# FFN matmuls planned per tile pair, one-tile products at 128 columns, constants made elsewhere

## The chip, the core and the metric

The kernel runs on one core of one Trainium2 chip. The metric is the device time of one execution in microseconds (us). Four engines compute side by side, each with its own instruction queue worked off in order: TensorE (PE, with its weight loads shown as PEld), VectorE (DVE), ScalarE (ACT) and GpSimd (POOL). SyncE (SP) issues DMAs; ACT can issue them too. Engines wait for one another through semaphores.

## The reference

The input x has 2 sequences of 1024 steps with 128 features. With LN for a layer norm without weights:

```
x = x + 0.5 * FFN(LN(x))
x = x + RNN(LN(x))
x = x + 0.5 * FFN(LN(x))
```

FFN is a mixture of experts: a shared one and 8 routed ones, each silu(x Wg) * (x Wu), taken through Wd, with 352 hidden features. A softmax router picks two of the eight for each token and weighs them. RNN is two layers, each with a weighted layer norm, a projection to a gate u and a candidate v, and a recurrence over all 1024 steps:

```
h = sigmoid(u) * tanh(v + h Wh + bh) + (1 - sigmoid(u)) * h
y = h Wout + bout
```

with a residual around each layer. Both FFNs use the same weights.

## The kernel before, in words

**Tiles and windows.** A tile is 64 steps of both sequences, 128 tokens; there are 16. Time is laid out by hand in windows of 64 slots. One slot is one step of the recurrence for both layers; layer 1 runs 76 steps (LAG) behind layer 0. Windows go from -2 to 18, and in each, every engine's program runs over k from 0 to 127, two half slots to a slot. The first step of the recurrence stands in slot 15 of window 0 and the last, 1100 steps later, in slot 26 of window 17. Windows -2 and -1 hold the start.

**A step of the recurrence.** PE makes three matmuls of 2 columns for each layer (L1027, zb from hist), ACT one tanh each (L670, into feed), DVE one scan each (L865, into hist) and one copy of the states for both (L891, feed).

**The FFN beside it.** Every tile goes through the first FFN (half "a") and, four windows later, through the second (half "b"). A pair n holds both at once: half a of tile n+1 and half b of tile n-3, in columns 0 to 127 and 128 to 255 of the same buffers. Pairs go from -1 to 18. Pairs 3 to 14 have two tiles; -1 to 2 have only a, and 15 to 18 only b.

**A job** is one chunk (of three) of one expert (of nine) for a pair, so 27 jobs a pair. It has six products: gate and up, each as three fp16 passes (gate_or_up, L981, into gu), then a silu on ACT (L681), a multiply on DVE for each half (multiply, L842, into hidden), and a down product on PE for each half in fp32 (down, L1003, into dn; each is two instructions in the trace). After the third chunk ACT weighs the result by the router's weight (weigh, L652) and POOL adds it up (accumulate, L538). gu, hidden, silu and dn have two buffers each. Products of job j wait until the multiplies of job j-2 are done.

**The plan.** plan() deals 270 units to the 64 slots of a window, ten to a job, in proportion to the room that other PE work (TAKEN) leaves. It is the same for all pairs and starts at FIRST_SLOT = -8, 8 slots before the pair's window. A job's units 4 to 9 are its products; its down products stand at units 20 and 22 from its start, two jobs later. Weighings keep away from slots in which ACT has a silu or other work.

**Columns.** wide() says which pairs are computed over all 256 columns though only one half is live: pairs 0 to 2, 15, 16 and five of the nine experts of 17. For these down makes both halves, too. The unused half holds zeros that POOL sets once (token_consts).

**Input of the FFN.** For each tile and half, ffn_input and route normalise, transpose, split into high and low fp16 and run the router: logits on PE and ACT (L641), top logit on DVE, exponentials on POOL (L504), and on to the weights comb (L523). AT_FFN gives the half slots. in_1 and drive_in do the same for layer 0 of the recurrence: statistics at half slot 1, then POOL's variance (L490), the projections, the gate.

**The start.** SP issues the loads in this order: x, the router's weights, the experts' weights, then the recurrent weights and nine small vectors, all twelve of these on one semaphore (w_loaded). Expert weights are split into high parts on ACT (split_high, L605) and low parts on DVE (split_low, L833), each placed at the start of an earlier job. The constants of the recurrence are made in window -1:
- POOL waits for all twelve loads at k = 0 and then makes hist, factors, feed; four coefficient tables (gate_consts, L478) at k = 24 to 72; the zeros at 88.
- At k = 108 ACT makes the high parts of the recurrent weights (recurrent_high), DVE the biases, a scaled weight and the low parts (biases, L701 to L722), and PE waits for all constants (L1013 to L1015).

The program prints the functions here:

## Time and profile before

| what | value |
|---|---|
| median of 3 runs | 988.9 us (988.72 to 989.84) |
| the profiled execution's own time | 989.57 us |
| its span, first to last instruction | 987.5 us |
| busy of the span: PE, PEld | 94%, 77% |
| busy of the span: DVE, ACT, POOL | 79%, 54%, 37% |
| mean granted TensorE clock | 0.99 of 2.4 GHz |
| critical chain, share by engine | PE 77%, DVE 11%, issue 5%, ACT 4% |
| products, down products, recurrence on PE (L981, L1003, L1027) | 427.2 + 287.6, 392.8, 341.5 + 271.6 us busy |

The busy time of matmuls overlaps, as they are pipelined and their ends are modelled; a busy PE is not one at its peak. A line of the form "x2" merges instructions, and the releaser in brackets is what ended the idle time before the line. The granted clock has two levels, 1.0 (2.4 GHz) and 0.5 (1.2 GHz); means lie between.

### The profile page before, as it was taken

The numbers are of one execution on the slowest core, as the hardware profiler recorded it, in microseconds if no ns is written. First come the engines' busy times: TensorE is split into PE (matmuls) and PEld (weight loads), VectorE is DVE, ScalarE is ACT, GpSimd is POOL, SyncE is SP. The second block draws the span as 40 slices with busy tenths as digits, with TensorE's granted clock in tenths as the row PEclk, the third lists the DMA queues.
The fourth block names the chain that finished last, engine by engine and source line by source line (L and its number), as shares of the span: only waits on it lengthen the run. The fifth ranks groups of instructions, "written<-read, shape, count | busy, mean of one in ns | idle before, by whom it ended". The sixth has DMA issues, their size and how long they took to land.

```text
span 987.5 us, 35948 instructions
## 1 busy us (share of the span) xinstructions
PE 931.7 (94%) x11796; PEld 757.0 (77%) x11796; DVE 775.4 (79%) x4842; ACT 537.4 (54%) x3074; POOL 366.8 (37%) x869
## 2 busy tenths in 40 slices
PE   3599999999999999999999999999999999999998
PEld 3587778777787878788777778787878788887776
DVE  3646778888898989888888889898989887876553
ACT  3433445456565655565656566565656565544344
POOL 2622222434434353526253434344343424121232
PEclk9799999999999999999999999999999999999999
DMA  8000000000000000000000000000000000000000
GB/s 238 6 1 4 2 6 2 6 2 3 8 3 8 2 8 2 8 2 9 3 2 8 2 8 2 8 3 8 3 7 3 5 3 4 3 6 2 5 2 6
DMA packets 12297, 10.18 MB, mean 10 GB/s; under 512 B 2032, under 2 KB 11088, under 8 KB 12112
## 3 DMA queue, kind: packets, MB, share of 16 engines
q1 hardware_dynamic: 12112, 7.89, 2.8%
q8 instruction: 94, 1.54, 0.6%
q14 instruction: 91, 0.75, 0.2%
HBM read 6.84 MB, written 1.05 MB: 8 GB/s over the span
## 4 chain that ended last, share of the span: by engine, by line
PE 77%; DVE 11%; issue 5%; ACT 4%; SPq 2%; POOL 1%; DMA 0%; DVEq 0%; POOLq 0%; ACTq 0%
PE gu L981 30%; PE dn L1003 23%; PE zb L1027 21%; DVE hist L865 7%; ACT feed L670 4%; DVE feed L891 2%; DVE hidden L842 1%; PE zb L912 1%; PE zb L918 1%; SPq L415 1%; PE zb L931 1%; DMA bo<-b_out 0%; SPq L428 0%; DVE st_fa L797 0%; PE zb L945 0%
## 5 line engine op out<-in xcount | busy, mean ns | idle before, releaser
L670 ACT ACTIVATE feed<-zb 128x4 f32<-128x4 f32 x2048 | 286.5, 178 | 391.9 <-PE zb L1027 386.4
L981 PE MATMUL gu<-xs,w_hi 128*128 128x256 f16 (+3 forms) x2160 | 427.2, 269 | 10.3 <-DVE w_lo L833 4.9
L865 DVE TENSOR_TENSOR_SCAN hist<-coef,feed 128x24 f16<-128x24 f32 x2048 | 341.5, 204 | 120.4 <-ACT feed L670 73.0
L1003 PE MATMUL dn<-wd,hidden 128*128 128x128 f32 (+1 forms) x2028 | 392.8, 290 | 12.0 <-DVE hidden L842 9.6
L1027 PE MATMUL zb<-hist,wh_hi 128*128 128x2 f16 x4096 | 341.5, 169 | 22.8 <-DVE hist L865 10.8
L1027 PEld LDWEIGHTS zb<-hist,wh_hi 128*128 128x128 f16 x4096 | 259.4, 96 | 134.5 <-DVE hist L865 95.3
L1003 PEld LDWEIGHTS dn<-wd,hidden 128*128 128x128 f32 (+1 forms) x2028 | 293.1, 191 | 54.8 <-DVE hidden L842 33.2
L981 PE MATMUL gu<-xs,w_lo 128*128 128x256 f16 (+3 forms) x1080 | 287.6, 269 | 0.0
L1027 PE MATMUL zb<-hist,wh_lo 128*128 128x2 f16 x2048 | 271.6, 164 | 0.0
L842 DVE SCALAR_TENSOR_TENSOR hidden<-gu,silu 128x128 f32<-128x128 f32 (+1 forms) x864 | 237.5, 275 | 41.9 <-ACT silu L681 41.5
L891 DVE TENSOR_TENSOR feed<-hist 128x16 f32<-128x16 f16 (+1 forms) x1099 | 202.7, 184 | 30.9 <-issue 1.8
L981 PEld LDWEIGHTS gu<-xs,w_hi 128*128 128x128 f16 (+1 forms) x2160 | 191.2, 106 | 21.1 <-issue 9.1
L1027 PEld LDWEIGHTS zb<-hist,wh_lo 128*128 128x128 f16 x2048 | 197.2, 99 | 2.2
L681 ACT ACTIVATE silu<-gu 128x256 f32<-128x256 f32 (+1 forms) x540 | 180.3, 334 | 32.9 <-PE gu L981 32.2
L538 POOL TENSOR_TENSOR acc_a<-weighted_a,acc_a 128x128 f32<-128x128 f32 x128 | 60.5, 473 | 229.1 <-ACT weighted_a L652 229.0
L538 POOL TENSOR_TENSOR acc_b<-weighted_b,acc_b 128x128 f32<-128x128 f32 x128 | 60.0, 469 | 161.3 <-ACT weighted_b L652 161.3
L981 PEld LDWEIGHTS gu<-xs,w_lo 128*128 128x128 f16 (+1 forms) x1080 | 114.8, 106 | 5.0
L743 DVE RECIPROCAL coef<-coef 128x16 f32<-128x16 f32 x256 | 60.0, 235 | 0.0
L652 ACT ACTIVATE weighted_a<-dn,comb_a 128x128 f32<-128x128 f32 x128 | 47.0, 367 | 9.5 <-POOL acc_a L538 7.6
L652 ACT ACTIVATE weighted_b<-dn,comb_b 128x128 f32<-128x128 f32 x128 | 46.9, 366 | 1.5 <-PE dn L1003 1.5
L504 POOL TENSOR_TENSOR rt_exps_b<-euler,rt_shifted_b 128x8 f32<-128x8 f32 x16 | 26.9, 1681 | 1.3
L504 POOL TENSOR_TENSOR rt_exps_a<-euler,rt_shifted_a 128x8 f32<-128x8 f32 x16 | 26.8, 1676 | 1.3
(129 smaller groups left out, 541.5 us busy)
## 6 DMA issues: line engine op xcount, KB each, us to landing
w<-expert_gate SPq DMA_DIRECT2D x4, 352.0 KB, 6.5
w<-expert_up SPq DMA_DIRECT2D x4, 352.0 KB, 7.2
x<-x SPq DMA_DIRECT2D x32, 32.0 KB, 2.1
wd<-expert_down SPq DMA_DIRECT2D x4, 256.0 KB, 6.4
out<-acc_b SPq DMA_DIRECT2D x32, 32.0 KB, 1.8
wd<-expert_down SPq DMA_DIRECT2D x2, 192.0 KB, 7.7
wi<-w_in SPq DMA_DIRECT2D x1, 256.0 KB, 6.7
w<-shared_gate SPq DMA_DIRECT2D x1, 176.0 KB, 2.5
```

Of the source, the lines that this page charges most:

```text
L504: pool.tensor_tensor(r["exps"][:], euler[:], r["shifted"][:], ALU.pow).then_inc(stg.sem["pool"], 1)
L538: pool.tensor_tensor(acc[:], weighted[h][:], so_far[:], ALU.add).then_inc(acc_done[h], 1)
L652: act.activation(weighted[h][:], dn[win.parity(w + e)][:, cols[h]], ACT.Copy, scale=weight).then_inc(weighted_ready[h], 1)
L670: act.activation(c_slots, z.unsqueeze(2).to_broadcast([P, SEQS, 2]), ACT.Tanh, scale=1.0 / Z_SCALE).then_inc(c_ready[l], 1)
L681: act.activation(silu[win.parity(w + j)][0:n, c], gu[win.parity(w + j)][0:n, 0, c], ACT.Silu, scale=UNSCALE).then_inc(silu_ready, 1)
L743: dve.reciprocal(coef[l][q][:, part, INVERSE], coef[l][q][:, part, GATE]).then_inc(stg.sem["dve"], 1)
L842: dve.scalar_tensor_tensor(out=hidden[win.parity(w + j)][0:n, c], in0=gu[win.parity(w + j)][0:n, 1, c], scalar=UNSCALE, in1=silu[win.parit ...
L865: dve.tensor_tensor_scan(out=hist[:, place(g, l):place(g, l) + STATE], data0=at_step(coef[l][d % 2], t), data1=feed[g % 2][:, l].rearrange ...
L891: dve.tensor_tensor(h_slots, states(g, on, HI), states(g, on, LO), ALU.add)\
L981: mm = pe.matmul(dst, part[g][:, r], src[:, low, c], start=(g == 0 and p == 0), stop=(p == last), skip_group_check=True)
L1003: mm = pe.matmul(dn[win.parity(w + e)][:, cols[h]], hidden[win.parity(w + j)][0:n, cols[h]], wd[0:n, j, :], start=(ch == 0 and h == first) ...
L1027: mm = pe.matmul(z, wh16[w][:, l, :], hist[:, place(g - 1, l) + slot:place(g - 1, l) + STATE:SLOTS], start=False, stop=(n == 2), skip_grou ...
```

## The change

- The plan is dealt for each pair on its own (deal, span_of). Most pairs go from slot -10 to 54 of their window. Pair 0 goes from 2 to 54, pair 16 from -10 to 41, pair 17 from -21 to 25 and pair 18 from -23 to 31.
- Down products stand 30 and 32 units after their job's start, three jobs behind (BEHIND), and hidden has three buffers.
- wide() is gone: a pair with one tile computes its own 128 columns, and down makes that half alone. The zeros are gone with it.
- Weighings keep away from busy slots only for pairs 3 to 15.
- The nine small loads go from SP to ACT, as ACT's first work after a Silu of one column (warm), on a semaphore of their own (small_loaded). The three recurrent weights stay on SP.
- POOL makes the recurrence's constants and the first coefficient table at once, and the other three tables in window 0 at k = 44, 60 and 80.
- DVE makes the biases in window -1 at k = 2, the scaled weight in window 0 at k = 4 (scale_in) and the low parts at k = 12 (recurrent_low); ACT the high parts in window 0 at k = 2. PE's wait for all constants in window -1 is gone; PE waits for the biases and the scaled weight before the projection, and for the rest before the first step.
- The first weight split stands at half slots 97 (ACT) and 104 (DVE) of window -2.

The diff, cut to its core:

```diff
+LATER_CONSTS = (44, 60, 80)
...
-FIRST_SLOT = -8
+FIRST_SPLIT = {LEAD_HI: -2 * HALVES + 97, LEAD_LO: -2 * HALVES + 104}
+BEHIND = 3
+SPAN = (-10, 54)
+SECOND_SPAN = (2, 54)
+END_SPANS = ((-10, 41), (-21, 25), (-23, 31))
...
+        warm = sb("warm", [P, 1])
...
-        hidden = [sb(f"hidden{q}", [P, 2 * TOK]) for q in range(2)]
+        hidden = [sb(f"hidden{q}", [P, 2 * TOK]) for q in range(BEHIND)]
...
+        small_loaded = sem("small_loaded")
-        POOL_CONSTS = 5 + 2 + SLOTS + 6 + 4 + 4
-        DVE_CONSTS = 13
+        SMALL_LOADS = 3 + 3 * LAYERS
+        RECURRENT_CONSTS = 5 + 2 + SLOTS + 6
+        BIAS_CONSTS, DVE_CONSTS = 10, 13
...
-            slots, slot, left = [], FIRST_SLOT, room[FIRST_SLOT % STEPS] * share
-            slots += [slot + STEPS for slot in slots[:20]]
-            downs = dict(a=[max(slots[10 * j + 20], made[j] + 1) for j in range(JOBS)],
-                         b=[max(slots[10 * j + 22], made[j] + 2) for j in range(JOBS)])
-            busy = set(ACT_BUSY) | {slot % STEPS for slot in made}
...
+        def span_of(n):
+            if n == 0:
+                return SECOND_SPAN
+            return END_SPANS[n - TILES] if n >= TILES else SPAN
+        def deal(n):
+            first, end = span_of(n)
+            room = [ROOM - TAKEN.get(slot % STEPS, 0) for slot in range(first, end + STEPS)]
+            share = 10 * JOBS / sum(room[:end - first])
+            slots, slot, left = [], 0, room[0] * share
+            while len(slots) < 10 * (JOBS + BEHIND):
                 while left < 0.5:
                     slot += 1
+                    left += room[slot] * share
+                slots.append(n * STEPS + first + slot)
                 left -= 1
+            return slots
+        def plan():
+            products, silus, multiplies = {}, {}, {h: {} for h in "ab"}
+            downs, weighs = {h: {} for h in "ab"}, {h: {} for h in "ab"}
+            units = {n: deal(n) for n in range(-1, TILES + 3)}
+            busy = {units[n][10 * j + 9] + 1 for n in units for j in range(JOBS)}
+            for n, slots in units.items():
+                for j in range(JOBS):
+                    for p in range(6):
+                        products.setdefault(slots[10 * j + 4 + p], {}).setdefault((n, j), []).append(p)
+                    made = slots[10 * j + 9] + 1
+                    silus.setdefault(2 * made, []).append((n, j))
+                    down = dict(a=slots[10 * (j + BEHIND)], b=slots[10 * (j + BEHIND) + 2])
+                    for m, h in enumerate("ab"):
+                        multiplies[h].setdefault(2 * made + 1 + m, []).append((n, j))
+                        downs[h].setdefault(2 * down[h] + 1, []).append((n, j))
+                    if j % CHUNKS == CHUNKS - 1:
+                        slot = down["b"]
+                        for h in "ab":
+                            slot += 1
+                            while 3 <= n < TILES and (slot in busy or slot % STEPS in ACT_BUSY):
+                                slot += 1
+                            busy.add(slot)
+                            weighs[h].setdefault(2 * slot, []).append((n, j))
+            accumulates = {h: {at + 1: jobs for at, jobs in weighs[h].items()} for h in "ab"}
+            return products, silus, multiplies, downs, weighs, accumulates
+        product_slots, silu_at, multiply_at, down_at, weigh_at, accumulate_at = plan()
+        first_products = sorted((slot, j) for slot, jobs in product_slots.items() for n, j in jobs if n == -1)
+        begin = [2 * next(slot for slot, i in first_products if i == j) for j in range(JOBS)]
...
-                    if begin[max(e * CHUNKS - lead, 0)] == k + (win.static + 1) * HALVES:
+            for e in range(FFNS):
+                if (FIRST_SPLIT[lead] if e == 0 else begin[e * CHUNKS - lead]) == win.static * HALVES + k:
-        def wide(win, w, e):
-            n = win.static + w
-            return 0 <= n <= TILES or n == TILES + 1 and e < FFNS // 2 + 1
...
-            sp.dma_start(lng[:], ln_g).then_inc(w_loaded, 16)
-            sp.dma_start(lnb[:], ln_b).then_inc(w_loaded, 16)
-            sp.dma_start(bu[:], b_in).then_inc(w_loaded, 16)
-            for l in range(LAYERS):
-                sp.dma_start(bv_all[:, l, :], b_vh[l, :].partition_broadcast(P)).then_inc(w_loaded, 16)
-                sp.dma_start(bh_all[:, l, :], b_h_row[l, :].partition_broadcast(P)).then_inc(w_loaded, 16)
-                sp.dma_start(bo[:, l, :], b_out[l, :].partition_broadcast(P)).then_inc(w_loaded, 16)
...
-                l, q = divmod(n, 2)
+                q, l = divmod(n, 2)
-            def token_consts():
-                for q in range(2):
-                    pool.memset(hidden[q][:, cols["b"]], 0.0).then_inc(consts_pool, 1)
-                    pool.memset(xs[q][:, :, cols["b"]], 0.0).then_inc(consts_pool, 1)
+            recurrent_consts()
+            gate_consts(0)
...
+                    if win.static == 0:
+                        pool.wait_ge(small_loaded, 16 * SMALL_LOADS)
...
-                    if win.static == -1:
-                        if k == 0:
-                            pool.wait_ge(w_loaded, 16 * 12)
-                            recurrent_consts()
-                        if k in (24, 40, 56, 72):
-                            gate_consts((24, 40, 56, 72).index(k))
-                        if k == 88:
-                            token_consts()
+                    if win.static == 0 and k in LATER_CONSTS:
+                        gate_consts(1 + LATER_CONSTS.index(k))
...
+            act.wait_ge(consts_pool, 2)
+            act.activation(warm[:], minus_half[:], ACT.Silu)
+            act.dma_start(lng[:], ln_g).then_inc(small_loaded, 16)
+            act.dma_start(lnb[:], ln_b).then_inc(small_loaded, 16)
+            act.dma_start(bu[:], b_in).then_inc(small_loaded, 16)
+            for l in range(LAYERS):
+                act.dma_start(bv_all[:, l, :], b_vh[l, :].partition_broadcast(P)).then_inc(small_loaded, 16)
+                act.dma_start(bh_all[:, l, :], b_h_row[l, :].partition_broadcast(P)).then_inc(small_loaded, 16)
+                act.dma_start(bo[:, l, :], b_out[l, :].partition_broadcast(P)).then_inc(small_loaded, 16)
...
-                act.wait_ge(w_loaded, 16 * 12)
+                act.wait_ge(w_loaded, 16 * 3)
...
+                    if win.static == 0:
+                        act.wait_ge(small_loaded, 16 * SMALL_LOADS)
+                    if win.static == 0:
+                        act.wait_ge(consts_dve, BIAS_CONSTS)
...
-                if win.static == 0:
-                    act.wait_ge(consts_dve, DVE_CONSTS)
-                    if win.static == -1 and k == HALVES - 20:
+                    if win.static == 0 and k == 2:
...
-                dve.wait_ge(w_loaded, 16 * 12)
+                dve.wait_ge(small_loaded, 16 * SMALL_LOADS)
...
+            def scale_in():
+                dve.wait_ge(w_loaded, 16 * 3)
+            def recurrent_low():
...
+                        if win.tile(d) < 2 and n == 0:
+                            dve.wait_ge(consts_pool, RECURRENT_CONSTS + 2 * win.tile(d) + l + 1)
...
-                dve.scalar_tensor_tensor(out=hidden[win.parity(w + j)][0:n, c], in0=gu[win.parity(w + j)][0:n, 1, c],
+                dve.scalar_tensor_tensor(out=hidden[j % BEHIND][0:n, c], in0=gu[win.parity(w + j)][0:n, 1, c],
...
-                    if win.static == -1 and k == HALVES - 20:
+                    if win.static == -1 and k == 2:
+                    if win.static == 0 and k == 4:
+                        scale_in()
+                    if win.static == 0 and k == 12:
+                        recurrent_low()
...
+                    if win.static == 0:
+                        pe.wait_ge(consts_dve, BIAS_CONSTS + 1)
...
-                c = slice(0, 2 * TOK) if wide(win, w, e) else span(on)
+                c = span(on)
...
-                first, last = ("a", "b") if wide(win, w, e) else (on[0][0], on[-1][0])
+                first, last = on[0][0], on[-1][0]
...
-                mm = pe.matmul(dn[win.parity(w + e)][:, cols[h]], hidden[win.parity(w + j)][0:n, cols[h]],
+                mm = pe.matmul(dn[win.parity(w + e)][:, cols[h]], hidden[j % BEHIND][0:n, cols[h]],
...
-                    if win.static == -1 and k == HALVES - 20:
-                        pe.wait_ge(w_loaded, 16 * 12)
-                        pe.wait_ge(consts_dve, DVE_CONSTS)
-                        pe.wait_ge(consts_pool, POOL_CONSTS)
...
+                                if g == 0:
+                                    pe.wait_ge(consts_dve, DVE_CONSTS)
+                                    pe.wait_ge(consts_pool, RECURRENT_CONSTS)
```

## Rows read from the trace of the kernel before

**Rows 1.** Page, part 1: busy us (share) xinstructions.

```profile
PE 931.7 (94%) x11796; PEld 757.0 (77%) x11796; DVE 775.4 (79%) x4842; ACT 537.4 (54%) x3074; POOL 366.8 (37%) x869
```

**Rows 2.** Busy time by stretch (length, busy of each engine, PEclk, DMA).

```profile
49.30:53.50 4.20, 4.15 (x23) 3.49 (x24) 1.25 (x9) 0.92 (x3) 1.26 (x5) 0.50 0.01 4
...
99.70:150.00 50.30, 48.60 (x596) 37.70 (x594) 37.51 (x231) 23.39 (x147) 13.08 (x31) 1.00 0.01 4
150.00:201.70 51.70, 50.57 (x680) 41.18 (x679) 42.25 (x273) 26.70 (x176) 18.27 (x43) 1.00 0.01 4
201.70:833.10 631.40, 614.36 (x8135) 501.07 (x8133) 547.90 (x3539) 378.52 (x2206) 262.86 (x612) 1.00 0.02 5
833.10:883.40 50.30, 49.13 (x678) 41.60 (x676) 39.82 (x259) 26.20 (x174) 13.30 (x31) 1.00 0.01 4
883.40:931.80 48.40, 46.82 (x522) 36.36 (x521) 31.63 (x197) 20.42 (x120) 10.22 (x24) 1.00 0.01 3
...
951.30:987.50 36.20, 31.02 (x331) 26.55 (x328) 13.64 (x53) 15.27 (x58) 11.70 (x27) 0.97 0.02 5
```

**Rows 3.** Timeline, DVE: start us, us, engine, line, what [idle before <-releaser].

```profile
44.95 0.16 DVE L701 TENSOR_SCALAR half_bu<-bu 128x2 f32<-128x2 f32 x1
...
48.30 0.29 DVE L718 TENSOR_SCALAR wi<-wi 128x256 f32<-128x256 f32 x1
...
63.19 0.21 DVE L865 TENSOR_TENSOR_SCAN hist<-coef,feed 128x24 f16<-128x24 f32 x1 [0.56 <-ACT feed L670]
...
347.09 0.31 DVE L865 TENSOR_TENSOR_SCAN hist<-coef,feed 128x24 f16<-128x24 f32 x2
...
347.99 0.31 DVE L865 TENSOR_TENSOR_SCAN hist<-coef,feed 128x24 f16<-128x24 f32 x2
...
951.09 0.21 DVE L865 TENSOR_TENSOR_SCAN hist<-coef,feed 128x24 f16<-128x24 f32 x1 [0.33 <-ACT feed L670]
...
956.10 0.28 DVE L806 SCALAR_TENSOR_TENSOR xs<-fT_b,xs 128x128 f16<-128x128 f32 x1
```

**Rows 4.** Timeline, PE.

```profile
14.97 0.31 PE L981 MATMUL gu<-xs,w_lo 128*128 128x128 f16 x1
...
16.07 0.22 PE L981 MATMUL gu<-xs,w_lo 128*128 128x128 f16 x1
...
28.65 0.80 PE L1003 MATMUL dn<-wd,hidden 96*128 96x128 f32 x2 [7.44 <-DVE hidden L842]
...
49.35 0.42 PE L981 MATMUL gu<-xs,w_hi 128*96 128x128 f16 x2 [3.71 <-issue]
```

**Rows 5.** Timeline, POOL.

```profile
25.49 0.17 POOL L465 MEMSET hist<- 128x24 f16 x2 [10.31 <-DMA bo<-b_out]
...
27.89 1.47 POOL L478 COPY coef<-factors 128x1536 f32<-128x1536 f32 x1
...
55.87 0.23 POOL L490 TENSOR_SCALAR ve_x<-mv_x 128x1 f32<-128x1 f32 x1 [0.85 <-DVE mv_x L753]
...
962.77 0.20 POOL L523 TENSOR_TENSOR comb_b<-rt_first_b,rt_second_b 128x8 f32<-128x8 f32 x1
```

**Rows 6.** Timeline, ACT.

```profile
956.40 0.18 ACT L641 ACTIVATE rt_logits_b<-zb 128x8 f32<-128x8 f32 x1
...
966.15 0.27 ACT L652 ACTIVATE weighted_b<-dn 128x128 f32<-128x128 f32 x1
...
983.71 0.37 ACT L652 ACTIVATE weighted_b<-dn,comb_b 128x128 f32<-128x128 f32 x1 [0.90 <-PE dn L1003]
```

**Rows 7.** Chain that ended last, 930 to 987.6 us: start us, us, what.

```profile
952.39 0.34 PE gu L981 x6
```

**Rows 8.** Waits, 201.7 to 833.1 us: us in total, times, longest.

```profile
PEld dn L1003 <- DVE hidden L842: 20.3, 83, 0.3
...
PE dn L1003 <- DVE hidden L842: 0.2, 1, 0.2
```

**Rows 9.** Timeline, PEld.

```profile
347.19 0.30 PEld L1003 LDWEIGHTS dn<-wd,hidden 128*128 128x128 f32 x2 [0.24 <-DVE hidden L842]
```

More of the change, by code:

```diff
@@ L288, in h_count @@
             return min(max(g - l * LAG, 0), T)
-        def plan():
-            room = [ROOM - TAKEN.get(slot, 0) for slot in range(STEPS)]
-            share = 10 * JOBS / sum(room)
-            slots, slot, left = [], FIRST_SLOT, room[FIRST_SLOT % STEPS] * share
-            for unit in range(10 * JOBS):
+        def span_of(n):
[8 more added lines that the diff above has]
+            while len(slots) < 10 * (JOBS + BEHIND):
@@ L297, in plan @@
                 while left < 0.5:
                     slot += 1
-                    left += room[slot % STEPS] * share
-                slots.append(slot)
+                    left += room[slot] * share
+                slots.append(n * STEPS + first + slot)
                 left -= 1
-            slots += [slot + STEPS for slot in slots[:20]]
-            products = [slots[10 * j + 4:10 * j + 10] for j in range(JOBS)]
-            made = [slots[-1] + 1 for slots in products]
-            downs = dict(a=[max(slots[10 * j + 20], made[j] + 1) for j in range(JOBS)],
-                         b=[max(slots[10 * j + 22], made[j] + 2) for j in range(JOBS)])
@@ L307, in plan @@
-            busy = set(ACT_BUSY) | {slot % STEPS for slot in made}
-            weighs = {h: [None] * JOBS for h in "ab"}
-            for j in range(CHUNKS - 1, JOBS, CHUNKS):
-                slot = downs["b"][j]
-                for h in "ab":
-                    slot += 1
-                    while slot % STEPS in busy:
-                        slot += 1
-                    busy.add(slot % STEPS)
-                    weighs[h][j] = slot
-            return products, made, downs, weighs
-        product_slots, silu_slots, down_slots, weigh_slots = plan()
@@ L352, in wide @@
-        def wide(win, w, e):
-            n = win.static + w
-            return 0 <= n <= TILES or n == TILES + 1 and e < FFNS // 2 + 1
+            if k % 2 == 0:
+                for (n, j), passes in product_slots.get(win.static * STEPS + k // 2, {}).items():
+                    w = n - win.static
+                    for g in range(2):
+                        if halves(win, w) and [p for p in passes if p // 3 == g]:
+                            yield j, w, halves(win, w), g, [p % 3 for p in passes if p // 3 == g]
@@ L357, in halves @@
+        def splits_at(win, k, lead):
+            for e in range(FFNS):
+                if (FIRST_SPLIT[lead] if e == 0 else begin[e * CHUNKS - lead]) == win.static * HALVES + k:
+                    yield e
         def halves(win, w):
```

23 lines of the change are left out of this document (3 added, 20 removed).

## The prediction

> **What bounds the kernel now.** I read the page's first part, then the busy time by stretch, then the timelines of single engines. TensorE is busy for 94% of the span [rows 1], but that busy time is modelled, so I went by the length of a slot, one step of the recurrence. The stretches are cut at layer 0's scan in slot 0 of a window, so each of windows 1 to 16 is 64 slots long [rows 2]. Its last 26 slots run from 931.8 us to the scan at 951.09 us [rows 2, 3]: 0.742 us a slot, one layer alone. This is the chain matmul, tanh, scan, matmul with nothing in its way, a floor no FFN work can lower. Window 0 stands on it too, with its single layer: its first scan is at 63.19 us, 49 slots later it is 99.7 us, 0.745 us a slot [rows 2, 3]. The twelve windows with two tiles take 631.4 us for 768 slots, 0.822 us a slot [rows 2]. The one-tile windows 1, 2 and 15 take 50.3, 51.7 and 50.3 us, window 16 takes 48.4 us, where 64 floors are 47.5 us [rows 2].
>
> So there are four places: the start before the first scan (63.2 us), one-tile windows just above the floor, two-tile windows 0.08 us a slot above it, and the tail of 36.2 us behind the last scan [rows 2, 3].
>
> **The start.** POOL sits 10.31 us in its wait for all twelve loads, accumulates nothing, and PE stands 7.44 us; later PE stands 3.71 us at the wait for the constants [rows 4, 5]. After the second stall TensorE's granted clock was 0.50, the 1.2 GHz level, for 4.2 us [rows 2], which loses up to another 2.1 us. The change takes away both waits on PE and POOL. What it puts in their place:
> - ACT issues nine loads before its first work. No row shows an ACT issue. Between nothing and the full delay, I let the first products start 0.7 us earlier than now: the first weight split moves ahead of DVE's wait for the router's exponentials, but ACT is late itself.
> - DVE makes the biases in slot 1 of window -1. They took from 44.95 to 48.30 us, 3.4 us [rows 3]. Queued behind them are the multiplies, and for those PE waits, with two gu buffers: about one job (0.9 us) is covered, so 2.5 us stay. If DVE has slack there, nothing; at worst 3.4 us.
> - POOL's memsets and its first copy of 1.47 us [rows 5] lie where POOL waits for tile 0 anyway. The other three copies go into window 0; by the time POOL is next needed they are done, but DVE may be slowed beside them: between 0 and 3 x 1.47 us, and I take 0.5 us.
> - SP loses nine issues; nobody waits behind them at that time. ACT's one-column Silu at the very start brings its table load forward, from a place where ACT waited for PE anyway: nothing.
>
> Pace: from 28.65 to 45.6 us (49.35 less 3.71) PE went through 16 jobs (a job is one chunk of one expert) in 17.0 us [rows 4], of which up to 2.2 us were half clock: 0.9 us a job. PE stopped at 21.2 us (28.65 less 7.44) with job 9 done. In the new order that point is 21.2 - 0.7 + 2.5 = 23.0 us; 17 more jobs end at 38.3 us. Then something else is late: the router of tile 1, whose logits are copied beside job 25, at about 36.3 us. In the tail the way from the logits to comb took from 956.40 to 962.77 plus 0.2 us, 6.6 us [rows 5, 6], which gives 42.9 us. Behind comb on POOL stands the variance of tile 0; from there to the first scan it took 55.87 to 63.19 us, 7.3 us [rows 3, 5], and I take off 1 us because PE has half the columns between. First scan at 49.3 us: **13.9 us gained**. Bounds: 9 us (ACT and biases at their worst) to 18 us (biases hidden).
>
> **One-tile windows.** The six products of a job at 128 columns took 0.34 us [rows 7], and one of two down products goes. That halves PE's work beside the chain. Over the floor these windows have 2.8 + 4.2 + 2.8 + 0.9 = 10.7 us [rows 2]. In window 0 the same columns cost nothing with one layer, so it is the meeting of two layers with products that costs. But DVE is a rival for it: in window 2 it is busy 42.25 of 51.7 us [rows 2], and its work is not reduced. And the weighings of these pairs no longer keep away from silu slots; each takes 0.37 us of ACT [rows 6] and can stand before a tanh. Between 0 and 10.7 us I take half, **5.5 us**. The products at 57 ns each (0.34 / 6) are read from the row. The Trainium skill ("TensorE: Matmul & The Clock Gate", section "Back-to-back issue gap") gives about 81 ns for a 128-column matmul in a stream with weight loads, and by that figure this term would be nearer 3 us (an estimate). This trace disagrees, and the measurement decides.
>
> **Two-tile windows.** The same number of instructions; what changes is that a down product stands three jobs behind and not two. Weight loads of down products waited for DVE's hidden 83 times there, 20.3 us in all [rows 8]. One of them: the load at 347.19 us had waited 0.24 us, and the slot from 347.09 to 347.99 us took 0.90 us [rows 3, 9], 0.15 us over the floor. A wait in a slot that has room costs nothing, and one in a full slot costs about those 0.15 us: 83 x 0.15 = **12.5 us**. With hidden three deep, a down product comes a whole job after its multiply, so the wait should be gone. Bounds: 0 (PE fills the same slot with other work; the plan now begins two slots earlier and deals jobs to other slots) to 20.3 us.
>
> **The tail.** Pair 18's weighings run from 966.15 to 983.71 us, 8 experts in 17.6 us, 0.73 us a job [rows 6]. Its first one needs three jobs and two of lag, so its products began at about 962.2 us. Its input was finished at 956.4 us (956.10 plus 0.28) [rows 3]; until 962.2 us PE worked off pair 17. The new plan ends pair 17's products at slot 24 of window 17, two slots before the last scan. So pair 18 begins at about 955.9 us, half a microsecond earlier than its input is ready now, as nothing stands between: 6.3 us. In return PE has little to do between 952 and 955.9 us. The clock stood at 1.2 GHz after the 3.71 us stall [rows 2, 4]; if it falls here too, up to 2.1 us go. I take 0.8 us off: **5.5 us gained**, bounds 3.5 to 7 us.
>
> **Sum.** 13.9 - 0.5 + 5.5 + 12.5 + 5.5 = 36.9 us off the profiled execution's 989.57 us (span 987.5 us) gives 952.7 us. The median of the runs is 0.67 us below the profiled one: 952.0 us.
>
> **Rivals.**
> 1. The waits on hidden were no part of the slots: PE takes them from room that it has. For it: the waits view shows PE itself idle only 0.2 us for hidden, the rest stands at the weight loads [rows 8]. Against it: the slot above, late by just that. Then 12.5 us less gain: 964.5 us. Chance 0.20. In the same way the change would not do what it says for the down products.
> 2. TensorE's clock falls in the one-tile windows with the old, thin span (1, 2 and 15), where PE gets half its work. For it: no row shows the clock at 2.4 GHz with so little work to the microsecond. Against it: gaps there stay within a slot. A lone 128-column product took 0.31 us at 1.2 GHz and 0.22 us at 2.4 GHz [rows 4]; three matmuls of a step come one behind the other, so I estimate a step's cost at one to three such differences, 0.09 to 0.27 us, and take 0.15 us: 192 steps at 0.89 us are 171 us against 152.3 us now, and 4.6 of the 5.5 us are lost: 952 + 18.6 + 4.6 = 975 us. Chance 0.12.
> 3. On the other side: the clock falls in every one-tile slot of the recurrence, windows 0 to 2, 15, 16 and the 26 slots of 17. 331 steps at 0.89 us are 294.6 us, now 256.5 us: 38 us lost, with the 5.5 us 43.6 us: 996 us, slower. It decides from about 0.88 us a step; at 0.84 us it would only eat half the gain. Against it: in the tail the 128-column stretch has a mean clock of 0.97 [rows 2]. Chance 0.05. The page's section "Loop structure matters more than you think" ties the clock to long waits of PE; by that the tail's gap is the danger and these windows are not. No run here shows which.
>
> **The numbers.** My forecast has 0.60, the rivals 0.20, 0.12 and 0.05, and 0.03 is left for an error that cancels the gain. Own range of the forecast: start 9 to 18, windows 0 to 10 and 0 to 20, tail 3.5 to 7, not all at one end at a time: 938 to 966 us. The range goes to 974 us to take in rival 1 and most of what lies between it and rival 2. About 0.2% (2 us) can be told from no change; faster 0.93, same 0.02, slower 0.05.
>
> **What would show it.** Right: first scan near 49 us; no PE wait over 3 us before it except beside the biases; PE's weight loads waiting for hidden under 5 us in the two-tile stretch and 0.80 us a slot there; windows 1, 2, 15 at 48 to 50 us; pair 18's first weighing near 960 us on the old time axis, 9 us behind the last scan, where it is 15 us now. Wrong: a granted clock of 0.5 inside the recurrence, slots of 0.82 us with the waits gone, or a start that keeps over 55 us.

## The result and the profile after

The changed kernel takes 1010.49 us, median of 4 runs (1008.94 to 1012.71), against 989.37 us for the kernel before on the same chip: ratio 1.0215, 95% interval 1.0191 to 1.0238. It is slower, where the forecast had 952 us. Its profiled execution took 1009.52 us, with a span of 1007.7 us against 987.5 before [rows 1].

The page of the changed kernel, parts 1 and 2, shows where to look: PE is as busy as before, but the row of the granted TensorE clock has a run of fives near the start and another at the end. There it is at 0.50, the 1.2 GHz level.

```profile
span 1007.7 us, 35372 instructions
PE 931.7 (92%) x11496; PEld 780.4 (77%) x11496; DVE 775.1 (77%) x4842; ACT 533.5 (53%) x3074; POOL 366.4 (36%) x865
PEclk9965555599999999999999999999999995555558
```

Busy time by stretch, changed kernel, cut at the same scans as [rows 2], for window 0 from the first scan, windows 1, 2, 3 to 14, 15, 16, the last 26 slots (window 17), and the tail. Behind the length stand the busy us (and instructions) of PE, PEld, DVE, ACT and POOL, then the granted clock, the DMA share and GB/s.

```profile
53.70:98.00 44.30, 37.22 (x349) 30.25 (x350) 28.32 (x141) 15.29 (x86) 13.28 (x24) 0.57 0.01 3
98.00:152.30 54.30, 51.13 (x542) 41.32 (x540) 37.66 (x230) 23.26 (x146) 13.04 (x31) 0.50 0.01 3
152.30:207.80 55.50, 53.32 (x631) 45.44 (x629) 42.71 (x274) 26.32 (x176) 18.07 (x43) 0.54 0.01 3
207.80:830.50 622.70, 603.20 (x8133) 503.29 (x8130) 547.27 (x3539) 378.27 (x2206) 263.81 (x612) 1.00 0.02 5
830.50:887.30 56.80, 54.59 (x631) 46.20 (x630) 39.66 (x260) 25.82 (x174) 13.40 (x31) 0.50 0.01 3
887.30:949.60 62.30, 54.59 (x524) 46.87 (x522) 32.37 (x204) 22.16 (x130) 11.68 (x27) 0.53 0.01 4
949.60:976.50 26.90, 22.50 (x193) 18.93 (x194) 11.12 (x67) 8.34 (x46) 2.31 (x6) 0.50 0.00 1
976.50:1007.70 31.20, 23.84 (x226) 20.73 (x225) 10.28 (x41) 11.08 (x41) 9.44 (x22) 0.77 0.02 6
```

Against [rows 2, 3] the start gained 9.5 us (first scan at 53.7, was 63.2), windows 3 to 14 gained 8.7 and the tail 5.2. The windows with one tile lost 43.6 us: 300.1 us in six stretches where there were 256.5. Together that is +20.2 us, the difference of the spans. So three of the four terms came in part, 23.4 us, and the fourth ate them nearly twice over.

In the slots, one timeline shows the loss. Changed kernel, window 1, slot 32, VectorE and PE around one scan:

```profile
124.55 0.31 DVE L893 TENSOR_TENSOR_SCAN hist<-coef,feed 128x24 f16<-128x24 f32 x2
...
124.59 0.31 PE L1011 MATMUL gu<-xs,w_lo 128*96 128x128 f16 x1
124.70 0.74 PE L1033 MATMUL dn<-wd,hidden 128*128 128x128 f32 x2
125.23 0.21 PE L1055 MATMUL zb<-hist,wh_hi 128*128 128x2 f16 x1
```

The scan starts at 124.55 us, but the next step's first matmul only at 125.23, 0.68 us later: PE is still at work on a product that began at 124.59 and on a down product that held it for 0.53 us. The same slot with 256 columns (kernel wide_even, below):

```profile
118.38 0.32 DVE L904 TENSOR_TENSOR_SCAN hist<-coef,feed 128x24 f16<-128x24 f32 x2
...
118.45 0.27 PE L1024 MATMUL gu<-xs,w_lo 128*96 128x256 f16 x1
118.56 0.39 PE L1046 MATMUL dn<-wd,hidden 128*128 128x128 f32 x2
118.78 0.17 PE L1068 MATMUL zb<-hist,wh_hi 128*128 128x2 f16 x1
```

A product takes PE 0.11 us in both: half the columns at half the clock. But a down product, 128 columns in either kernel, takes 0.53 us where it took 0.22. A one-tile job thus costs PE 6 x 0.11 + 0.53 = 1.19 us after the change, and 6 x 0.11 + 2 x 0.22 = 1.10 us with twice the columns and two downs. The change halved the work of these windows and saved PE nothing.

### The profile page after: what moved, and what is told of

It is laid out like the page before. It is cut to its first block, busy times and chain, and to the rows that moved or that the text cites. A ratio compares the mean times of both kernels' runs of the same rounds, so it can differ in the third digit from the quotient of the medians.

```text
span 1007.7 us, 35372 instructions
## 1 busy us (share of the span) xinstructions
PE 931.7 (92%) x11496; PEld 780.4 (77%) x11496; DVE 775.1 (77%) x4842; ACT 533.5 (53%) x3074; POOL 366.4 (36%) x865
## 4 chain that ended last, share of the span: by engine, by line
PE 75%; DVE 13%; issue 5%; ACT 5%; POOL 1%; DMA 1%; SPq 0%; DVEq 0%; POOLq 0%; ACTq 0%
PE gu L1011 30%; PE dn L1033 21%; PE zb L1055 20%; DVE hist L893 8%; ACT feed L685 3%; DVE feed L919 1%; DVE hidden L866 1%; PE zb L948 1%; PE zb L942 1%; DMA w<-expert_up 1%; PE zb L961 1%; PE zb L975 1%; DVE fn_a L748 0%; DVE y L748 0%; ACT silu L696 0%
## 5 line engine op out<-in xcount | busy, mean ns | idle before, releaser
L1011 PE MATMUL gu<-xs,w_hi 128*128 128x256 f16 (+3 forms) x2160 | 424.6, 278 | 28.8 <-DVE hidden L866 19.4
L1055 PEld LDWEIGHTS zb<-hist,wh_hi 128*128 128x128 f16 x4096 | 271.3, 99 | 149.0 <-DVE hist L893 114.7
L1055 PE MATMUL zb<-hist,wh_hi 128*128 128x2 f16 x4096 | 347.9, 171 | 32.9 <-DVE hist L893 22.2
L1033 PE MATMUL dn<-wd,hidden 128*128 128x128 f32 (+1 forms) x1728 | 374.0, 318 | 1.2 <-DVE hidden L866 1.2
L1011 PE MATMUL gu<-xs,w_lo 128*128 128x256 f16 (+3 forms) x1080 | 299.3, 279 | 0.0
L1033 PEld LDWEIGHTS dn<-wd,hidden 128*128 128x128 f32 (+1 forms) x1728 | 284.7, 216 | 5.0 <-DVE hidden L866 1.6
L1011 PEld LDWEIGHTS gu<-xs,w_hi 128*128 128x128 f16 (+1 forms) x2160 | 201.2, 116 | 45.9 <-DVE hidden L866 28.7
L919 DVE TENSOR_TENSOR feed<-hist 128x16 f32<-128x16 f16 (+1 forms) x1099 | 199.8, 182 | 35.5 <-DVE hist L893 1.8
L1055 PEld LDWEIGHTS zb<-hist,wh_lo 128*128 128x128 f16 x2048 | 207.6, 105 | 6.5
L1011 PEld LDWEIGHTS gu<-xs,w_lo 128*128 128x128 f16 (+1 forms) x1080 | 129.5, 120 | 3.4
L511 POOL TENSOR_TENSOR rt_exps_a<-euler,rt_shifted_a 128x8 f32<-128x8 f32 x16 | 27.4, 1715 | 1.3
```

The source lines that it names most:

```text
L511: pool.tensor_tensor(r["exps"][:], euler[:], r["shifted"][:], ALU.pow).then_inc(stg.sem["pool"], 1)
L919: dve.tensor_tensor(h_slots, states(g, on, HI), states(g, on, LO), ALU.add)\
L1011: mm = pe.matmul(dst, part[g][:, r], src[:, low, c], start=(g == 0 and p == 0), stop=(p == last), skip_group_check=True)
L1033: mm = pe.matmul(dn[win.parity(w + e)][:, cols[h]], hidden[j % BEHIND][0:n, cols[h]], wd[0:n, j, :], start=(ch == 0 and h == first), stop= ...
L1055: mm = pe.matmul(z, wh16[w][:, l, :], hist[:, place(g - 1, l) + slot:place(g - 1, l) + STATE:SLOTS], start=False, stop=(n == 2), skip_grou ...
```

## The experiments

Twelve kernels ran. For all of them, the stretches in us (lengths in each one's profiled execution, cut as above; medians of several runs may lie some us off the profiled one), the mean granted clock in window 1, the median, and its ratio to the kernel before on the same chip. The kernels ran on several chips, on which the kernel before took 989.3 to 991.2 us, so the ratios compare better than the medians.

| kernel | first scan | w0 | w1 | w2 | w3-14 | w15 | w16 | 26 slots | tail | clock | median | ratio (95%) |
|---|---|---|---|---|---|---|---|---|---|---|---|---|
| before | 63.2 | 36.5 | 50.3 | 51.7 | 631.4 | 50.3 | 48.4 | 19.3 | 36.4 | 1.00 | 989.4 | 1 |
| changed | 53.7 | 44.3 | 54.3 | 55.5 | 622.7 | 56.8 | 62.3 | 26.9 | 31.2 | 0.50 | 1010.5 | 1.0191-1.0238 |
| narrow_only | 61.1 | 40.2 | 56.2 | 57.9 | 631.8 | 56.4 | 52.9 | 20.3 | 37.4 | 0.50 | 1015.4 | 1.0239-1.0273 |
| wide_back | 54.9 | 40.8 | 49.2 | 50.4 | 627.5 | 52.0 | 58.4 | 25.4 | 31.2 | 1.00 | 987.9 | 0.9977-0.9996 |
| wide_behind2 | 58.3 | 42.0 | 50.7 | 51.9 | 644.9 | 53.5 | 62.3 | 29.0 | 33.6 | 1.00 | 1028.6 | 1.0380-1.0414 |
| even_spans | 52.1 | 42.9 | 54.3 | 55.3 | 623.4 | 55.2 | 52.2 | 20.1 | 35.3 | 0.50 | 993.0 | 1.0027-1.0056 |
| wide_even | 54.6 | 39.8 | 49.1 | 50.3 | 623.3 | 50.3 | 49.1 | 19.3 | 34.1 | 1.00 | 976.5 | 0.9841-0.9871 |
| wide_even_pieces | 55.4 | 37.0 | 49.1 | 50.3 | 623.3 | 50.3 | 49.1 | 19.3 | 34.1 | 1.00 | 972.8 | 0.9808-0.9837 |
| wide_even_behind2 | 57.9 | 40.7 | 50.3 | 51.6 | 635.8 | 50.5 | 48.5 | 19.3 | 35.7 | 1.00 | 992.8 | 1.0012-1.0030 |
| narrow_downs | 53.7 | 40.9 | 49.3 | 50.1 | 627.2 | 49.5 | 48.6 | 19.6 | 34.3 | 0.97 | 977.0 | 0.9848-0.9879 |
| narrow_twice | 55.4 | 43.8 | 52.5 | 52.7 | 627.4 | 52.6 | 50.7 | 19.7 | 38.9 | 1.00 | 989.9 | 0.9993-1.0012 |
| products_twice | 54.2 | 42.4 | 49.3 | 50.2 | 622.9 | 49.7 | 49.5 | 19.3 | 35.9 | 1.00 | 975.5 | 0.9834-0.9880 |
| best_a | 51.8 | 37.0 | 49.1 | 50.3 | 623.5 | 50.3 | 49.0 | 19.3 | 34.1 | 1.00 | 965.7 | 0.9745-0.9772 |
| best_b | 50.7 | 37.0 | 49.1 | 50.3 | 623.1 | 50.2 | 49.1 | 19.4 | 32.1 | 1.00 | 964.4 | 0.9737-0.9763 |

### narrow_only: one edit to the kernel before

```
-            return 0 <= n <= TILES or n == TILES + 1 and e < FFNS // 2 + 1
+            return False
```

> The kernel before with one edit: products and down products of one-tile pairs at 128 columns. Theory: this edit alone lets the granted clock fall to 0.50 in windows 0 to 2 and 15 to 17; with the old, even spans slots at half clock cost about 0.85 to 0.9 us, 331 of them, so 25 to 40 us slower than before: 1014 to 1030 us. Rival (128 columns are less work, and the loss came from the new spans): 979 to 989 us, not slower than before.

Measured 1015.4 us. Busy time by stretch, windows 1 and 15 of this kernel:

```profile
101.30:157.50 56.20, 52.36 (x541) 41.22 (x540) 37.41 (x230) 23.27 (x146) 13.11 (x31) 0.50 0.01 3
...
847.20:903.60 56.40, 54.66 (x624) 45.47 (x622) 39.82 (x259) 25.79 (x174) 13.18 (x31) 0.50 0.01 3
```

128 columns alone bring the clock down and cost 27.4 us in the one-tile stretches (283.9 against 256.5). Spans, constants and start are those of before, so none of them is needed for it.

### wide_back and even_spans: undo the columns, or undo the spans

wide_back is the changed kernel with wide(), and the zeros it needs, put back. even_spans keeps the narrow columns:

```
-            if n == 0:
-                return SECOND_SPAN
-            return END_SPANS[n - TILES] if n >= TILES else SPAN
+            return SPAN
```

> The changed kernel with products and down products of one-tile pairs taken back to 256 columns, all else as changed. Theory (128 columns let TensorE's granted clock fall to 0.50 in the one-tile windows, and the products at half rate hold up the recurrence): granted clock 1.00 from the first scan to the last, windows 0, 1, 2, 15, 16, 17 back to about 36.5, 50.3, 51.7, 50.3, 48.4 and 19.3 us, so some 43 us less than the changed kernel: about 967 us. Rival (the shorter spans of the last pairs and the weighings that no longer keep away from silu slots cost it, not the clock): windows 15 to 17 stay above 56, 60 and 25 us, and the time stays above 985 us.

> The changed kernel with the span of every pair as in the middle (-10 to 54), 128 columns kept. Theory: the clock still falls to 0.50 in windows 0 to 2 and 15 to 17, so windows 1, 2 and 15 keep 54 to 57 us; windows 16 and 17, where jobs are no longer packed, give back about 15 of their 21 us, and the tail takes 6 us more: about 1000 us. Rival (packing is the cause): back to 975 us or less.

The clock in wide_back is 1.00 up to the middle of the last 26 slots (945.9 us, 0.50 from there to 958.6), and windows 1 and 2 are as short as forecast, but I was wrong about the ends: 987.9 us, not 967. Windows 15 and 16 and the last slots stay 17.8 us over those of before, as the rival had it. even_spans is the mirror image: clock 0.50, windows 1 and 2 no better, but windows 15 and 16 and the last slots 18.5 us shorter than in the changed kernel, its tail 4.1 us longer. So there are two separate losses. The theory of wide_back had only the clock; that of even_spans had both, with 1000 us where 993.0 came. Window 16, wide_back above, even_spans below:

```profile
874.80:933.20 58.40, 51.22 (x591) 44.54 (x589) 32.88 (x203) 22.18 (x130) 11.60 (x27) 1.00 0.02 4
```

```profile
883.20:935.40 52.20, 49.13 (x469) 39.39 (x467) 31.88 (x197) 20.37 (x120) 10.21 (x24) 0.50 0.02 4
```

At full clock, the new spans bring more matmuls into window 16 (591; in wide_even, below, it has 523) and it takes 58.4 us, where wide_even takes 49.1. The time is not spread over the slots. In windows 15 to 17 of wide_back sixteen slots take 1.36 to 1.73 us, together 13.6 us more than 0.742 us each; no slot of wide_even takes more than 1.07 us there. In every one of the sixteen, and in no other slot, PE stands at the first product of a job until VectorE's multiply of two jobs earlier is done, since gu has two buffers. The recurrence's matmuls are queued behind that product. From the waits of wide_back from 822.8 to 958.6 us, and the timeline of one such slot:

```profile
PE gu L1026 <- DVE hidden L879: 10.5, 16, 0.8
```

```profile
921.08 0.21 DVE L906 TENSOR_TENSOR_SCAN hist<-coef,feed 128x24 f16<-128x24 f32 x1 [0.34 <-ACT feed L698]
...
921.53 0.39 PE L1026 MATMUL gu<-xs,w_hi 128*128 128x256 f16 x2 [0.69 <-DVE hidden L879]
...
921.76 0.61 PE L1048 MATMUL dn<-wd,hidden 128*128 128x128 f32 x4
...
922.20 0.17 PE L1070 MATMUL zb<-hist,wh_hi 128*128 128x2 f16 x1
...
922.67 0.21 DVE L906 TENSOR_TENSOR_SCAN hist<-coef,feed 128x24 f16<-128x24 f32 x1 [1.05 <-ACT feed L698]
```

The changed kernel has the same sixteen waits, in the same slots; wide_even, even_spans and best_b (below), whose pairs have 56 slots or more, have none. PE's time alone does not explain the loss: 27 jobs of 1.10 us in pair 17's 46 slots are 0.65 us a slot, and with the six matmuls of a step, 0.16 us (118.78 to 118.94 in wide_even), that is 0.07 us over the chain's 0.742, an estimate of some 3 us in all. So packing costs by the wait it makes. Whether a third gu buffer would take that wait away was not tested.

### wide_even and wide_even_pieces: both undone, then POOL's copies

> The changed kernel with 256 columns for one-tile pairs and the span -10 to 54 for every pair: of the change the start, the three-behind order and the constants are left. Theory now (three losses add up: the clock in one-tile windows, packing of jobs at the ends, POOL's copies in window 0): first scan at 52 us, window 0 near 39.6 us (the copies stay), windows 1 and 2 as in wide_back 49.1 and 50.4, windows 3 to 14 near 625, windows 15 to 17 as before 50.2, 48.4 and 19.3, tail 35.5: 969 us, faster than before. Rival (the weighings that no longer avoid silu slots in one-tile windows cost the 16 us that wide_back lost in windows 16 and 17): windows 16 and 17 stay near 58 and 25 us, 985 us.

> As wide_even, with POOL's three copies of window 0 cut into eight pieces each, every piece behind a scan of its own slot. Theory (a copy of 1.46 us holds up a scan on VectorE by about 0.9 to 1.2 us in slots 20, 26 and 40): window 0 drops by 3 us, to 36.6 us, no slot near 1.7 us, and the time is 3 us less than wide_even. Rival (window 0 is long because of something else there, such as its products): same as wide_even.

wide_even (wide_back's edit and even_spans' together) gives 976.5 us, faster than before. Its profiled execution has 971.7 us and is its fastest; the sum of the expectation, 969, is 7 us under the median. The median run is 5 us longer than the profiled one; a difference of that size is found in the last section, but the other runs left no trace. Windows 16 and 17 are those of before within 0.7 us, so the weighings, which still don't avoid silu slots there, cost next to nothing: that rival falls. VectorE and POOL of wide_even in window 0:

```profile
57.29 1.46 POOL L491 COPY coef<-factors 128x1536 f32<-128x1536 f32 x1
...
57.58 1.23 DVE L904 TENSOR_TENSOR_SCAN hist<-coef,feed 128x24 f16<-128x24 f32 x1
...
59.34 0.21 DVE L904 TENSOR_TENSOR_SCAN hist<-coef,feed 128x24 f16<-128x24 f32 x1 [0.33 <-ACT feed L696]
```

A scan of 0.21 us takes 1.23 us when it falls into POOL's copy: it ends as the copy does. The second edit cuts the copies:

```
-                    if win.static == 0 and k in LATER_CONSTS:
-                        gate_consts(1 + LATER_CONSTS.index(k))
+                    if win.static == 0 and 36 <= k < 36 + 3 * 2 * PIECES and k % 2 == 0:
+                        pool.wait_ge(h_ready[0], rnn_slot(win, k) + 1)
+                        gate_piece(1 + (k - 36) // (2 * PIECES), (k - 36) // 2 % PIECES)
```

Window 0 drops by 2.8 us to 37.0, as expected. The Trainium skill ("SBUF — State Buffer", "SBUF: two separate sides") says that VectorE and GpSimd share one pair of ports, which a VectorE instruction with two inputs in SBUF and a GpSimd instruction that reads SBUF can't use at once: the first holds it for its whole length, and the other blocks. The scan has two such inputs, coef and feed, and the copy reads factors; the rows agree.

### wide_behind2 and wide_even_behind2: down products two jobs behind

> As wide_back, but with down products two jobs behind, as before, and hidden two deep. Forecast's third term (down products waited for DVE's multiply): 8 to 9 us slower than wide_back, with waits of weight loads for hidden near 20 us in the two-tile windows and 0.82 us a slot. Rival (those waits were no part of the slots, the gain came from the other order of the products): same as wide_back within 2 us, 0.81 us a slot with the waits there.

> As wide_even, with down products two jobs behind by the formula of before (hidden stays three deep). Theory (the waits for hidden were in the slots, as the forecast's third term had it): windows 3 to 14 about 7 us longer, 632 us, with PE's weight loads waiting for hidden some 20 us there. Rival (the gain came from dealing the jobs two slots earlier): windows 3 to 14 within 2 us of wide_even.

wide_behind2 sets BEHIND = 2, and wide_even_behind2 only moves the down products:

```
-                    down = dict(a=slots[10 * (j + BEHIND)], b=slots[10 * (j + BEHIND) + 2])
+                    down = dict(a=max(slots[10 * (j + 2)], made + 1), b=max(slots[10 * (j + 2) + 2], made + 2))
```

wide_behind2 lost 40 us, not 8 to 9, 17.4 of them in windows 3 to 14. It lacks the two max() of before, so a down product can stand in the slot of its own multiply; that this is the reason was not tested, and the run tells little. wide_even_behind2 is the fair test: windows 3 to 14 take 635.8 us, 12.5 more than wide_even, where 7 were expected. Weight loads in that stretch, first wide_even_behind2, then the changed kernel, whose list, like wide_even's, has no weight load waiting for hidden:

```profile
PEld dn L1046 <- issue: 11.9, 47, 0.4
PEld dn L1046 <- DVE hidden L877: 10.2, 37, 0.6
```

```profile
PEld zb L1055 <- DVE hist L893: 71.5, 289, 0.6
PEld zb L1055 <- issue: 5.9, 12, 0.7
PEld zb L937 <- DVE xn L748: 1.4, 8, 0.2
```

So the waits were no free time, as forecast, though the list names hidden for 10.2 us, not 20; another 11.9 us of the same loads stand under "issue". That they make up all of the 12.5 us is not shown: the edit also moves the down products to other slots.

### narrow_downs, narrow_twice, products_twice: is it the clock or the narrow matmul?

> As wide_even, with the down products of one-tile pairs left narrow (one instead of two of 128 columns), products at 256. Theory (the clock asks for PE's work, wherever it comes from, and the loss is the clock, not the columns): if the granted clock stays at 1.00 in the one-tile windows, they are as short as in wide_even or 1 us shorter each, 965 to 969 us; if it falls to 0.50 there, they go to 54 us and the time to 985 to 993 us. Rival (narrow work itself costs, at any clock): longer one-tile windows at a granted clock of 1.00.

narrow_downs halves only the down products. In windows 1, 2, 15 and 16 the clock stayed at 0.97 to 1.00 and they are 1.3 us shorter together than in wide_even. Window 0, at a mean clock of 0.87, is 1.1 us longer. So at full clock fewer down products bring next to nothing here. The time, 977.0 us, is in neither forecast; windows 3 to 14, where nothing was changed, are 3.9 us longer than in the profiled execution of wide_even (see the last section).

narrow_twice and products_twice take even_spans and issue matmuls a second time, into the half of the PSUM bank that nobody reads:

```
+                    if spare:
+                        mm = pe.matmul(*spare, start=False, stop=(p == last), skip_group_check=True)
```

> As even_spans (all of one-tile work at 128 columns), with each product and down product of pairs 0 to 17 that has one tile issued a second time, on the same 128 columns, into the half of its PSUM bank that nobody reads. Theory (TensorE's clock falls for want of work on PE, whatever the shape of the matmuls): with the work doubled the granted clock stays at 1.00 in the one-tile windows, windows 1, 2 and 15 go from 54.3, 55.4 and 55.2 us back to 49 to 51 us, and the kernel with the throwaway work is about 17 us faster than even_spans: 974 to 978 us. Rival (128-column matmuls cost by themselves, by their weight loads for instance): twice as many of them make these windows longer than in even_spans, over 993 us.

> As narrow_twice, with only the six products of a one-tile job issued a second time; its one down product stays single. In narrow_twice the granted clock was back at 1.00, but windows 1, 2 and 15 took 52.5, 52.7 and 52.6 us, not 49 to 51. Theory (the rest is the doubled down product: each has two f32 weight loads of 0.30 us together, which a 55 ns product ahead of them does not hide): with the clock still at 1.00 nearly everywhere, these windows go to 50 to 51 us, and the time to 980 to 985 us. Rival (narrow products as such hold up the recurrence, at any clock): they stay above 52 us.

narrow_twice, with downs doubled too, had the clock back at 1.00, and windows 1, 2 and 15 went down by 1.8 to 2.6 us; the expected 17 us were 3. Here the rival was half right: narrow matmuls have a cost of their own. products_twice shows which. Its PE in slot 32 of window 1, and its windows 1 and 15:

```profile
120.91 0.22 PE L1017 MATMUL gu<-xs,w_lo 128*96 128x128 f16 x1
120.97 0.44 PE L1038 MATMUL dn<-wd,hidden 128*128 128x128 f32 x2
121.25 0.17 PE L1060 MATMUL zb<-hist,wh_hi 128*128 128x2 f16 x1
```

```profile
96.60:145.90 49.30, 44.27 (x703) 36.55 (x701) 37.59 (x230) 23.36 (x146) 13.02 (x31) 1.00 0.02 4
...
819.00:868.70 49.70, 47.50 (x787) 40.31 (x784) 40.08 (x259) 26.56 (x173) 13.32 (x31) 1.00 0.02 4
```

All shapes are those of the change, there is twice the work in products, and the kernel is 17.5 us faster than even_spans (975.5 against 993.0): these windows are 5.0 to 5.5 us shorter at a granted clock of 1.00. That settles the clock. The time is 4.5 us under the lower end of its forecast. What narrow_twice lost in these windows must then hang on its doubled down products, the only difference.

### best_a and best_b: a version that beats both

best_a puts one bias instruction into every fourth slot (`if win.static == -1 and k in range(2, 2 + 9 * 8, 8): next(steps)`). best_b adds:

```
-END_SPANS = ((-10, 41), (-21, 25), (-23, 31))
+END_SPANS = ((-10, 50), (-14, 42), (-22, 42))
-            return 0 <= n <= TILES or n == TILES + 1 and e < FFNS // 2 + 1
+            return n == 0 and e >= FFNS // 2 or 1 <= n <= TILES or n == TILES + 1 and e < FFNS // 2 + 1
```

> As wide_even_pieces, with the nine bias instructions of VectorE in window -1 not in one slot but one every fourth slot from slot 1. Theory (the 3.4 us of biases in one piece hold up a multiply and a weight split, for which PE stands 2.8 us): that stall goes, the first scan comes 2 to 3 us earlier than in wide_even_pieces (55.4 us), and the time is 2 to 3 us less, about 970 us. Rival (something else is as late at the start, the router of tile 1 for instance): first scan within 1 us of wide_even_pieces.

> As best_a, with three more edits: spans of pairs 16, 17 and 18 of -10 to 50, -14 to 42 and -22 to 42 (a mild packing, so that pair 17 ends while pair 18's input is made), and the first four experts of pair 0 at 128 columns, since they lie before the first scan or next to it. Theory: the tail goes from 34.1 to about 31.5 us, windows 16 and 17 lose 1 us by the packing, the first scan comes 1 to 2 us earlier: 967 us. Rival (the packing costs as it did in wide_back, 1 us for each us of tail, or the clock falls behind the narrow start): same as best_a or slower.

best_a: the first scan comes 3.6 us earlier than in wide_even_pieces, and the time is 965.7 us. best_b: 964.4 us, 2.5% under the kernel before, where the changed kernel is 2.2% over it. The mild spans take 2.0 us off the tail and leave windows 15 and 16 and the last slots within 0.1 us. Its interval overlaps best_a's, so the 1.3 us between them are not shown by the medians.

## Why the prediction was wrong

**One-tile windows**: the step that failed first. The working read "the six products of a job at 128 columns took 0.34 us" in a tail at a mean clock of 0.97, and from "that halves PE's work beside the chain" took 5.5 us of gain. That tail had a job every 0.73 us; window 1 has 27 jobs in 54.3 us, one every 2.0 us, so the row was read where PE had far more to do. The half work is what cost: the clock fell in window 0 and stayed at 0.50 from 59.6 to 202.9 us, until two-tile work began. At 0.50 a product takes as long as at 256 columns, and a lone down product more than twice as long. The 57 ns a product hold at full clock alone (0.06 us in products_twice); at 0.50 they are 0.11. Along the runs the loss of 43.6 us splits into 20.1 for the spans (changed to even_spans, w0 to last slots), 22.1 for the clock (even_spans to wide_even), 2.8 for the copies (wide_even to wide_even_pieces), less 1.4 that the new order gives there (255.1 against 256.5). Taken the other way round, by wide_back, it is 23.9 for the clock and 18.3 for the spans.

**Rival 3** was the mechanism, at 0.05, and gave 996 us. It forecast 294.6 us for these stretches, and they took 300.1; that these are so close is luck, as half of the loss was not the clock. The tail's mean clock of 0.97 was the argument against it, and against rival 2, the same fall in fewer windows, that "gaps there stay within a slot". The Trainium skill's page "TensorE: Matmul & The Clock Gate" ("Loop structure matters more than you think"), which ties the clock to long waits of PE, was weighed on the same side. The trace disagrees: in window 1 PE was busy for 51.13 of 54.3 us, and the clock was 0.50 throughout; and from 822 us to the next fall at 831.0 us no idle time of PE was over 0.20 us.

**The spans** had no cost in the sum at all: the working priced what ending pair 17 early brings to the tail, 5.5 us, and not what packing the jobs of pairs 16 and 17 takes from the windows in which they land: with 256 columns 15.4 us from windows 16 and 17 (58.4 + 25.4 against 49.1 + 19.3) and 1.7 from window 15. The sixteen waits of products for multiplies hold up the slots that make 13.6 of it. No rival had it.

**Window 0's copies**: 0.5 us taken, bounds 0 to 4.4; measured 2.8.

**The start**: 13.9 us forecast, bounds 9 to 18; measured 9.5. Timeline of the changed kernel, ACT, PE, VectorE and POOL:

```profile
13.02 0.88 ACT L618 ACTIVATE w_hi<-w 128x352 f16<-128x352 f32 x2 [4.52 <-DMA w<-expert_up]
...
14.45 0.45 PE L1011 MATMUL gu<-xs,w_hi 128*96 128x128 f16 x2 [3.75 <-DVE hidden L866]
...
21.95 0.34 PE L1011 MATMUL gu<-xs,w_hi 128*128 128x128 f16 x2 [2.79 <-DVE w_lo L857]
...
45.23 0.20 POOL L530 TENSOR_TENSOR comb_a<-rt_first_a,rt_second_a 128x8 f32<-128x8 f32 x1
45.53 0.23 POOL L497 TENSOR_SCALAR ve_x<-mv_x 128x1 f32<-128x1 f32 x1
...
53.75 0.21 DVE L893 TENSOR_TENSOR_SCAN hist<-coef,feed 128x24 f16<-128x24 f32 x1
```

The working had one stall, the biases, at 2.5 us; that was 2.79. It missed the one ahead: ACT's next weight split waits 4.52 us for its load, the silus of the first jobs stand behind it, and PE stops for 3.75 us. SP issued that load at 5.06 us before the change and at 5.07 us after it, but the split began at 9.77 us before and at 13.02 after. In the eleven other kernels with the nine small loads on ACT it began at 12.82 to 14.33 us, in narrow_only, which leaves them on SP, at 9.47. So the working, which had ACT late by its own issues, missed that the expert weights come over 3 us later; no run moves these loads alone. Job 9, set down for 23.0 us, was done at 25.9: the step of this term that failed. The comb of tile 1 came at 45.4 us, not 42.9, and from the variance to the first scan it took 8.2 us, not 6.3; the clock was 0.50 from 46.0 to 52.5 us there, and whether that is the reason was not tested.

**Two-tile windows**: 12.5 us forecast for the waits on hidden; undoing that part alone costs 12.5 us. That these waits lie in the slots is as forecast; that the two numbers are equal is luck, as the price of a wait, 0.15 us, was read from one slot and the list has other counts (37 waits for hidden, not 83). The windows gained only 8.7 because the rest of the new order costs some 4 there (635.8 us two behind, against 631.4 before). Rival 1 falls.

**The tail**: 5.5 us forecast, 5.2 measured. Pair 18's first weighing came 10.7 us behind the last scan, where 9 was forecast and it was 15. But even_spans, without the packing, has a tail only 4.1 us longer and windows 15 to 17 that are 18.5 us shorter.

## What to carry to other kernels

Work that looks wasted can be what holds TensorE's clock up: before taking columns away from matmuls that already hide beside something else, find a stretch of the trace with that little work and read its granted clock, and price the loss over every stretch that would look so. A plan that moves work forward must be priced where it lands, slot by slot, and not only where it leaves: look above all for a wait, on a buffer for instance, that now stands in the queue ahead of the critical path. And a copy on an idle engine is not free if it holds up the engine on the critical path, as GpSimd's copies did with VectorE's scans.

## What the runs showed of the hardware

A PE that is busy for 94% of a window on the profile's page can still be at 0.50, with no wait of PE over 0.3 us in it (window 1 of the changed kernel); doubling its products, to no purpose, brings 1.00 back.

An f32 down product of 128 columns is dearer than an f16 product of as many. From its start to the next matmul it took 0.28 us at full clock behind products of 0.06 us (products_twice), 0.22 behind products of 0.11 us (wide_even), and 0.53 at half clock.

A hundredth of a us between POOL and VectorE seems to decide 0.3 us. Slot 56 of window 6, wide_back and then the changed kernel, the same instructions:

```profile
398.08 0.61 DVE L906 TENSOR_TENSOR_SCAN hist<-coef,feed 128x24 f16<-128x24 f32 x2
...
398.18 0.45 POOL L558 TENSOR_TENSOR acc_b<-weighted_b,acc_b 128x128 f32<-128x128 f32 x1
```

```profile
409.16 0.31 DVE L893 TENSOR_TENSOR_SCAN hist<-coef,feed 128x24 f16<-128x24 f32 x2
...
409.27 0.50 POOL L545 TENSOR_TENSOR acc_b<-weighted_b,acc_b 128x128 f32<-128x128 f32 x1
```

In wide_back POOL's sum starts 0.10 us behind the first of two scans and holds up the second by 0.30 us; 0.11 us behind, it doesn't. This is where wide_back's windows 3 to 14, with the same work, lose their 4.8 us against the changed kernel: 4.4 of them lie in slots 56, 57 and 63, and slots 56 and 63 take about 1.0 us in most of the windows, where the changed kernel has mostly 0.74 or 0.75. narrow_downs and narrow_twice, at 627 us too, lose theirs in the same slots (4.3 and 4.4 us, against wide_even and products_twice). What decides which way an execution goes was not tested.
